# A two-layer residual kernel on one core: loads from two queues, split folds, label masks on another engine, and the second layer's taps prepared one group earlier

**Profiler page.** How to read it: one execution, slowest core, us unless ns; L and a number is a source line. 1 busy time by engine, 2 the same in 40 slices (tenths; PEclk the granted TensorE clock), 3 DMA queues, 4 the chain that set the end, 5 groups by cost and what they waited for, 6 DMA issues and landing times.

```text
span 204.5 us, 2648 instructions
## 1 busy us (share of the span) xinstructions
PE 187.6 (92%) x898; PEld 155.4 (76%) x898; DVE 132.3 (65%) x158; ACT 90.4 (44%) x162; POOL 105.1 (51%) x136
## 2 busy tenths in 40 slices
PE   6685579999999999999999999479999999999994
PEld 2354458788888888888888888357899999999994
DVE  2342879845846708619645611943499999999983
ACT  4330194223313763322640513171377777777720
POOL 1289788899940037398000002332277666777630
PEclk9999979999999999999999999957999999999999
DMA  5998992000000000000000008600177888888544
GB/s 142 318 368 367 375 370 88 0 0 0 0 3 2 0 0 0 0 3 2 0 0 0 3 13 231 231 0 0 51 221 288 281 293 293 299 289 286 224 153 155
DMA packets 13548, 27.34 MB, mean 134 GB/s; under 512 B 2624, under 2 KB 3424, under 8 KB 12640
## 3 DMA queue, kind: packets, MB, share of 16 engines
q1 hardware_dynamic: 13536, 27.19, 37.8%
HBM read 18.71 MB, written 8.47 MB: 133 GB/s over the span
## 4 chain that ended last, share of the span: by engine, by line
PE 76%; DMA 5%; POOL 5%; DVE 4%; ACT 3%; SPq 3%; issue 3%; DVEq 0%
PE y_ps L592 12%; PE y_ps L593 12%; PE y_ps L594 12%; PE y_ps L699 8%; PE y_ps L698 8%; PE y_ps L697 8%; PE y_ps L599 4%; PE y_ps L695 3%; DMA a_raw<-in_a_t 3%; PE low_ps L584 3%; PE low_ps L586 3%; PE low_ps L585 3%; DVE low_sel L759 2%; DMA t_raw<-k_pad 2%; SPq L262 1%
## 5 line engine op out<-in xcount | busy, mean ns | idle before, releaser
L466 POOL TENSOR_TENSOR t_s<-t_raw,t_s 128x512 fp32r<-128x512 f32 x32 | 42.1, 1317 | 36.9 <-ACT t_s L510 36.9
L592 PE MATMUL y_ps<-xs,w_s 128*128 128x512 f32 x128 | 51.8, 405 | 7.8 <-DVE w_s L747 7.8
L593 PE MATMUL y_ps<-xs,w_s 128*128 128x512 f32 x128 | 51.4, 402 | 0.0
L594 PE MATMUL y_ps<-xs,w_s 128*128 128x512 f32 x128 | 51.4, 402 | 0.0
L778 DVE TENSOR_TENSOR xs<-x_all,xs 128x512 fp32r<-128x512 f32 x32 | 38.0, 1187 | 6.0 <-ACT xs L522 5.8
L592 PEld LDWEIGHTS y_ps<-xs,w_s 128*128 128x128 f32 x128 | 25.0, 195 | 15.2 <-DVE w_s L747 9.9
L697 PE MATMUL y_ps<-xs,t_s 128*128 128x256 f32 (+2 forms) x96 | 34.7, 362 | 0.0
L699 PE MATMUL y_ps<-xs,t_s 128*128 128x256 f32 (+2 forms) x96 | 32.3, 337 | 0.0
L698 PE MATMUL y_ps<-xs,t_s 128*128 128x256 f32 (+2 forms) x96 | 32.3, 336 | 0.0
L774 DVE COPY x_all<-y_ps 128x512 f32<-128x512 f32 x16 | 11.0, 691 | 32.8 <-PE y_ps L599 32.5
L510 ACT CAST t_s<-t_raw 128x512 fp32r<-128x512 f32 x32 | 19.9, 621 | 22.9 <-PE y_ps L695 16.8
(11 more groups left out here) (129 smaller groups left out, 235.4 us busy)
## 6 DMA issues: line engine op xcount, KB each, us to landing
t_raw<-k_pad SPq DMA_DIRECT2D x32, 256.0 KB, 4.2
out<-x_all SPq DMA_DIRECT2D x31, 256.0 KB, 3.5
x_all<-in_xt SPq DMA_DIRECT2D x7, 1024.0 KB, 5.7
x_all<-in_xt SPq DMA_DIRECT2D x4, 256.0 KB, 5.1
w_raw<-in_w_t SPq DMA_DIRECT2D x4, 256.0 KB, 6.4
b_raw<-in_b_t SPq DMA_DIRECT2D x1, 256.0 KB, 4.1
out<-x_all SPq DMA_DIRECT2D x2, 128.0 KB, 1.7
a_raw<-in_a_t SPq DMA_DIRECT2D x1, 240.0 KB, 5.6
```

What stands on the lines that cost most here:

```text
L466: g.tensor_tensor(t_s[:, 1, k % TS, :], t_raw[:, k % TR, ::-1], f32(t_s[:, 0, k % TS, :]), ALU.subtract).then_inc(t_lo_done, 1)
L592: mm(o, w_s[:, 0, c, w], hi, start=first, stop=False)
L593: mm(o, w_s[:, 1, c, w], hi, start=False, stop=False)
L594: return mm(o, w_s[:, 0, c, w], lo, start=False, stop=False)
```

**Starting point.**

- median of 3 runs: 204.95 us (204.89 to 205.73)
- profiled execution, its own time: 206.63 us
- profiled execution, span from first to last instruction: 204.5 us
- PE busy: 187.6 us, 92% of the span
- DVE, POOL, ACT busy: 132.3, 105.1, 90.4 us
- mean granted TensorE clock: 0.975 of full speed

**Reference program.**

```
def _L0_cond_ref(x, labeler_index, W, lora_A, lora_B_w):
    base = jnp.einsum('bsi,oi->bso', x, W)
    labelers_A = lora_A[labeler_index]
    low = jnp.einsum('bsi,bir->bsr', x, labelers_A)
    delta = jnp.einsum('bsr,or->bso', low, lora_B_w) * LORA_SCALING
    return base + delta
...
def _L1_cond_ref(u, log_dt, C, log_A_real, A_imag, D, length):
    K = _get_kernel(log_dt, C, log_A_real, A_imag, Lq)
    ...
    y = jnp.fft.irfft(uf * kf[None], n=n)[..., :Lq]
    y = y + u * D[:, None]
    return y * mask[:, None, :]
x = x + _L0_cond_ref(x, itok_B_0_2, ...)
x = x + _L1_cond_ref(x, ..., itok_B_78_3631)
```

**Change tried.** It has five parts.

1. ACT issues the loads of A's first chunk, of the fold's first 32 rows of B and of `a0`, before its first cast. SP issues the rest, with W's chunk 0 second and chunk 1 ahead of x's chunks 2 and 3.
2. The fold of chunk 0 runs alone and first on PE; the other three run after the first three `y_products`. The copy of the fourth fold's result from PSUM (`fold_kept`) is gone.
3. The label masks are computed on DVE, on 32 partitions, straight from the integers, and POOL's subtraction of A's rest goes to DVE too.
4. In group 0, all of W's splits stand ahead of `select_low(0)`; `times_b` of group 0 runs after all `y_products`.
5. ACT evaluates the functions in group 3 ahead of that group's casts, the reciprocal is in group 3 (before 4), and the factors' split, their product and the copy are in group 5 (before: split in 5, product at the head of 6, copy in 6). The first two `split_t_hi` move from group 7 into group 6.

```diff
-KPROD_G = 6
-RECIP_G = 4
+RECIP_G = 3
+KPROD_G = 5
...
             load_first(0)
-            sp.dma_start(a_raw[:, 0, :, :], a_t[:, 0, :, :]).then_inc(a_load[0], 16)
-            sp.dma_start(a0[:], a0_t).then_inc(fold_load, 16)
-            sp.dma_start(b_raw[:], b_t).then_inc(fold_load, 16)
             load_w(0)
             load_first(1)
             sp.dma_start(a_raw[:, 1:CH, :, :], a_t[:, 1:CH, :, :]).then_inc(a_load[1], 16)
+            sp.dma_start(b_raw[RANK:P, :], b_t[RANK:P, :]).then_inc(fold_load[1], 16)
+            load_w(1)
             load_first(2)
             load_first(3)
-            load_w(1)
...
+            act.dma_start(a_raw[:, 0, :, :], a_t[:, 0, :, :]).then_inc(a_load[0], 16)
+            act.dma_start(b_raw[0:RANK, :], b_t[0:RANK, :]).then_inc(fold_load[0], 16)
+            act.dma_start(a0[:], a0_t).then_inc(fold_load[0], 16)
             split_first_hi(0)
...
             for g in range(1, G):
+                if g == FUNCS_G:
+                    act.wait_ge(k_args, 1)
+                    s.activation(half_a[:], half_a[:], ACT.Tanh).then_inc(k_funcs, 1)
+                    s.activation(mag, mag, ACT.Exp).then_inc(k_funcs, 1)
+                    s.activation(phase[:], phase[:], ACT.Sin, scale=2.0 * math.pi).then_inc(k_funcs, 1)
+                    stack_highs(g)
...
+                    if g == KPROD_G and m == 1:
+                        pe.wait_ge(k_factors_hi, 1)
+                        pe.wait_ge(k_factors_lo, 1)
```

More of the change, by code:

```diff
@@ L130, in conditioned_residual @@
         a_load = [sem(f"a_load{i}") for i in range(2)]
-        fold_load = sem("fold_load")
+        fold_load = [sem(f"fold_load{i}") for i in range(2)]
         idx_load = sem("idx_load")
@@ L318, in _ @@
                             ALU.subtract).then_inc(a_diffed_rest, 1)
[L319 to L321 removed]
+            plus_one(1)
             pool.wait_ge(x_hi_done, CH)
@@ L549, in _ @@
                     for h in range(2):
-                        split_t_hi(h)
                         split_x1_hi(h)
[L552 to L558, removed]
+                if g != FUNCS_G:
+                    stack_highs(g)
+                if g == KPROD_G:
+                    act.wait_ge(k_factors, 1)
+                    s.copy(fac_s[0], phase[:, 0:NQ + NP]).then_inc(k_factors_hi, 1)
                 take_y(g, 0)
@@ L616, in _ @@
             low_products(0, 0, True, False)
[L618 to L622, removed]
             for m in range(CH):
                 pe.wait_ge(w_lo_done, 1 + m // 2)
-                if m == CH - 1:
-                    pe.wait_ge(fold_kept, 1)
                 y_products(0, m, 0, True)
-            pe.wait_ge(a_lo_rest, 1)
+                if m == 0:
+                    pe.wait_ge(fold_load[1], 16)
+                    pe.wait_ge(w_added, 2)
+                    for c in range(1, CH):
+                        last = fold(c)
+                    last.then_inc(folded, 1)
+            pe.wait_ge(a_lo_done, 2)
             for c in range(1, CH):
@@ L794, in _ @@
             split_x_lo(0, 1, 2, 2)
+            dve.wait_ge(a_hi_done, 2)
+            v.tensor_tensor(a_s[:, 1, 1:CH, :], a_diff[:, 1:CH, :], f32(a_s[:, 0, 1:CH, :]),
+                            ALU.subtract).then_inc(a_lo_done, 1)
             split_x_lo(0, 2, 3, 3)
             add_w(2)
+            add_w(3)
             split_w_lo(2)
-            add_w(3)
             split_w_lo(3)
-            dve.wait_ge(lab_masks, NLAB - 1)
+            add_w(4)
+            dve.wait_ge(idx_load, 16)
+            lab_i = idx_i[0:RANK, 0, :]
+            step(v.tensor_scalar(lab_f[:], lab_i, 0.0, float(NLAB), ALU.is_lt, ALU.mult))
+            step(v.tensor_tensor(lab_f[:], lab_f[:], lab_i, ALU.add))
+            v.tensor_scalar(lab_first[:], lab_f[:], 1.0, None, ALU.is_equal).then_inc(masks, 1)
+            for l in range(2, NLAB):
+                v.tensor_scalar(lab_mask[:, l - 2, :], lab_f[:], float(l), None,
+                                ALU.is_equal if l < NLAB - 1 else ALU.is_ge).then_inc(masks, 1)
+            split_w_lo(4)
+            dve.wait_ge(masks, NLAB - 1)
             select_low(0)
-            add_w(4)
-            split_w_lo(4)
+            split_x_lo(1, 0, 2, splits(1) - 1)
             split_stack(0)
@@ L834, in _ @@
                         .then_inc(k_factors_lo, 1)
+                take_y(g, 1)
                 if g == G - 1:
```

103 lines of the change are left out of this document (43 added, 60 removed).

**Predicted.** PE was taken to bound the kernel except for waits in the start and group 7. Terms -6.5 + 0.7 + 2.1 - 7.4 = -11.1 us, against the median of 204.95, gave 193.9 us, range 191.8 to 198.3.

**After the run.** Faster: a run takes 4.1% less time than it did.

The changed kernel takes 197.07 us (median of four runs, 195.43 to 197.60), the kernel before, beside it, 205.12 us (204.89 to 205.73). The ratio is 0.959, with an interval of 0.9528 to 0.9651. The forecast was 193.9 us with a range of 191.8 to 198.3: the direction and the range held, the point was 3.2 us too low. Medians in this document are over all runs of a kernel; a ratio leaves out runs more than 1.5% above the kernel's fastest, and so can be lower than the medians make it.

The account below looks back on a forecast made before the run.

Parts of the forecast that it names:

- list of signs: Would be wrong if x's last chunk landed clearly after 11.1, the clock fell in group 5 or start, or PE waited in group 3.
- (a): Rival: the new wait in group 5 pulls the clock down to 1.2 GHz; 197.1 us, chance 0.15.
- (b): Rival: the start gives half, since any delay in DVE's 10.8 us without a gap comes out in full; 197.1 us, chance 0.16.
- Group 7's wait and its 14.60 us: Term 4: in group 7 PE's wait and the half clock go, 22.00 to 14.60 us, -7.4 us, between -4.2 and -7.4.
- POOL's 13.22 for 13.6: In the start, POOL's first `plus_one` after x's last chunk would be chunk 2's, at 13.6 us.
- no wait in group 3: Functions in group 3 cost 0, hidden by the selection; rival: `k_args` comes no earlier, PE waits 1.6 us, 195.5 us, chance 0.08.
- the masks as the cause of the late W: In the start, the masks on POOL stood ahead of `plus_one` of chunks 2 and 3, done only at 19.49 us.
- Term 1: The start: PE starts group 1 at 25.9 us instead of 32.44, -6.5 us, bounds -7.6 and -3.3.
- PE beside it: In the start: chunk 1's products from 15.6, 36 matmuls at 0.228 to 23.9, 1 us wait for DVE, group 1 at 25.9.
- Term 2: Groups 1 to 4: DVE and POOL meetings on SBUF cost 0 to 0.85 us each; +0.7 us for all.
- Term 3: Product in group 5: PE waits for the factors' cast and split, +2.1 us, between 1.7 and 2.9.
- I count nothing for the second queue: Loads at the start: a second issuer saves only issue time, so the loads alone give nothing, within 0.7 us either way.

Follow-up runs that it names:

- 16 warm-ups: Kernel with the factors split in group 4 and GpSimd's long instructions cut in four, with 16 warm-up matmuls instead of 8: 192.64 us, ratio 0.938.
- cut alone: Changed kernel with GpSimd's three instructions over 2112 columns in group 2 cut into four pieces each, without the early factor split: 197.46 us, ratio 0.9555.
- 12 warm-ups: Changed kernel with 12 matmuls of zeros at the start instead of 8: 197.77 us, ratio 0.9606.
- taps alone: Kernel before with only part 5 of the change; loads, folds and masks as before: 200.93 us, ratio 0.9798.
- the kernel again: The changed kernel, unchanged, run again as a base of comparison: 198.37 us, ratio 0.9564.
- one queue: Changed kernel with ACT's three first loads put back on SP's queue, right behind x's first chunk: 198.06 us, ratio 0.9589.
- masks back: Changed kernel with the label masks computed on POOL again, ahead of `plus_one(2)`: 200.19 us, ratio 0.975.

**Why the prediction was right in its direction and 3.2 us off.**

By its own list of signs the prediction went wrong in two places, though the time lies in its range: the clock fell in group 5 and in the start. That 197.07 is so near the 197.1 of rivals (a) and (b) is luck: (a) came at half its price and not in every execution, (b) put the loss on DVE, and a part of the 3.2 us belongs to which executions were profiled.

**What held.** Group 7's wait and its 14.60 us came out as forecast, with the tiles' first cast at 114.62 on ACT waiting for no transfer. POOL's 13.22 for 13.6, the 1.86 us wait for 2.1 in group 5, no wait in group 3, and the masks as the cause of the late W are each seen above; the masks' cost on DVE was 1.2 us for 1.6.

**Term 1, "-6.5 us", was too large.** Two steps of it failed. "PE beside it" reckoned every product at 0.228 us, and a wait of 1 us for DVE behind them. The first stretch ran at 0.43, chunk 1's products began at 17.44 for 15.6, DVE's list ended at 23.87 for 24.9, and PE and not DVE was the end: group 1 began at 26.53 in the profile (-5.9 us) and at 27.84 in the mean of six. With the clock up (16 warm-ups) it began at 25.36, against the forecast 25.9; that is near, but there too PE did not wait for DVE ahead of `times_b`, so the forecast's wait was wrong in either case. How much of the time the clock of the start took is not settled: in the median 16 warm-ups were worth 0.6 us. Then the subtraction from the median: the text said that the profiled execution lay 0.8% above it, but took terms read in the long one off the short one. Another execution of that start was 1.35 us shorter.

**Term 2, "+0.7 us"**, was 0.25 us of wait in the profile of the changed kernel and 1.7 us in its second one, a longer execution. Its bound of 0.85 us for a meeting was too narrow: a DVE instruction lost 3.3 and 3.7.

**Term 3, "+2.1 us", was too small**: a wait of 1.86 and 1.6 us of half rate, together 3.5, and 3.4 and 3.1 us in the two pairs of kernels that differ in this wait. This is rival (a), to which I gave 0.15. The arguments against it, that the wait is half as long and PE had been busy throughout, did not keep the clock up. Nor is it certain: of the seven profiles with this wait three have 3.4 us at 1.2 GHz (the one shown, cut alone, 12 warm-ups) and four none (taps alone, the kernel again, one queue, masks back). In the two others it begins with the product itself, as in "cut alone", where its matmuls start 0.21 us apart (0.12 in the profile above, 96.61 to 96.73):

```profile
97.03 0.43 PE L665 MATMUL k_bank<-t_s 128*128 128x256 f32 x1 [1.86 <-DVE t_s L836]
97.26 0.42 PE L666 MATMUL k_bank<-t_s 128*128 128x256 f32 x1
97.47 0.42 PE L667 MATMUL k_bank<-t_s 128*128 128x256 f32 x1
```

What makes the clock fall behind one such wait and not behind another stays open.

**"I count nothing for the second queue"** was right in the sum, not in the step: `a0` landed later, and PE waited 1.9 us for it.

The sum in the profiled span: -5.9 + 0.3 + 3.5 - 7.4 = -9.5; the spans differ by 204.5 - 195.5 = 9.0, and 0.5 us over the groups is not placed. By the runs of the two halves, the start gained 5.4 for 5.8 and the taps 4.1 for 5.3, so the larger miss is in the taps, where Term 3 lies. Forecast for the profiled run was 195.5 us, measured 197.34: 1.8 of the 3.2 us. The other 1.4 is that this run lay 1.68 us above the median before and 0.27 above it after.

**What to carry to other kernels.**

A short wait of the engine that bounds the kernel is priced twice: once as the wait, once as the clock behind it, which may or may not fall; give that second price a place in the sum and not only in a rival. Terms that are read in one profiled execution should be set against that execution's own time, or against several, before they are taken off a median. Where two engines meet on SBUF, the cost depends on which comes first, and a long instruction cut in pieces lessened it here (2.2 us in place of 4.5 to 4.9).

**What the runs showed of the hardware.**

- Products ran at 1.2 GHz from the first fold or shortly behind it (6.4 to 9 us) up to 13.6 to 17.6 us in all profiles of the changed start with 8 or 12 warm-up products, though PE waited at most 0.8 us in that stretch; an idle time of 0.7 to 3.1 us lay ahead of it. With PE busy from 2.49 us up to the first fold this did not occur, in one profile. The kernel before kept a granted clock of 1.00 up to 28.0 us with an idle time of 0.8 us there. The profile's granted clock read 1.00 over such stretches in some executions: the distance of the products tells it better.
- A wait of 1.9 us in a busy stretch of PE was followed by 3.4 us at 1.2 GHz in three profiles of seven and by none in four.
- A 64 KB load took 5.0 us from ACT's queue beside SP's large ones, and 2.9 us fourth in line on SP's own.
- A VectorE subtraction of 1024 columns took 1.2 us alone, 2.2 us behind a GpSimd instruction of 1.97 us that was half done, and 4.5 to 4.9 us behind one of 4.75.
